# Edge layer 3 of a four-layer graph network: another order of work, products moved to ScalarE, comparison matrices stored and loaded

### What does this kernel compute?

```python
msg_s = (s_n @ Ws_src)[src] + (s_n @ Ws_dst)[dst]
msg_v = einsum('ncx,cd->ndx', v_n, Wv_src)[src] + einsum('ncx,cd->ndx', v_n, Wv_dst)[dst]
y0, y1 = rsh[:, 0], rsh[:, 1:4]                       # e0 and the edge's vector
w1 = rbf @ W_rbf
m1_s, m1_v = _cg_tp(msg_s, msg_v, y0, y1, w1[...])    # s*y0, v.y1, s*y1, v*y0, v x y1, weighted
a = leaky_relu((m1_s @ W_alpha).reshape(e, H, AS_), 0.2)
a = sum(a * alpha_dot, -1)
amax = segment_max(a, dst)
ex = exp(a - amax[dst]); den = segment_sum(ex, dst); alpha = ex / den[dst]
val_s = m1_s @ Ws_val
val_v = einsum('ecx,cd->edx', m1_v, Wv_val) * sigmoid(val_s @ Wg)[..., None]
m2_s, m2_v = _cg_tp(sigmoid(val_s), val_v, y0, y1, w2...)
h = concatenate([m2_s @ Ws_vlin, einsum('ecx,cd->edx', m2_v, Wv_vlin)])   # by head
agg = segment_sum(alpha * h, dst)
out = node + concatenate([agg_s @ Wps, agg_v @ Wpv])
```

### What was edited?

In edge layer 0 ScalarE's queue now also stores every step's comparison matrices to memory (`sels`), and edge layer 3 loads them into four buffers instead of loading the destinations and comparing. In edge layer 3 the e0 products of the second messages go from VectorE to ScalarE, column by column with the edge value as a per-partition scale; the exponentials are made a second time on ScalarE, eight times wide, so that one VectorE product over 384 elements takes the place of three over 128. `ve`, `c1`, `c2` and `dot` get a second buffer. The order of stages changes on all engines: `make_first` is split in two, `weigh` moves before `maxima`, TensorE makes the radial weights inside the first map after two tiles of it, and ScalarE's gates, exponentials and e0 products stand between its copies of transposes. TensorE's loop body goes from 2 to 4 steps.

```diff
         sp.dma_start(self.drow[p][:, :], row.to_broadcast([P, STEP + 2])).then_inc(sig[f"dst_loaded{p}"], 16)
+
+    def load_sel(self, sp, t, p4):
+
+        reach(sp, self.sig["summed"], SUB * t - 3 * SUB)
+        sp.dma_start(self.sel[p4][:, :, :].rearrange("p j e -> p (j e)"), self.pr.sels[bass.ds(t * P, P), :]).then_inc(
+            self.sig[f"sel_loaded{p4}"], 16)
+
+    def store_sel(self, act, t, p):
+
+        reach(act, self.sig["sel_made"], t + 1)
+        act.dma_start(self.pr.sels[bass.ds(t * P, P), :], self.sel[p][:, :, :].rearrange("p j e -> p (j e)")).then_inc(
+            self.sig[f"sel_stored{p}"], 16)
...
-    def make_sel(self, dve, t, p):
+    def make_sel(self, dve, t, p, kept=False):
 
         sig, pr = self.sig, self.pr
+        if kept:
+            reach(dve, sig[f"sel_stored{p}"], dma_count(t - 2, p, 16))
...
-            rolled(act, T, [(silu, 0)] + [(copies, 1)] * cross + [(take_both, 2, 1), (take_scalars, 2)])
+            rolled(act, T, [(silu, 0)] + [(copies, 1)] * cross + [(take_both, 2, 1), (take_scalars, 2)] + [(lambda t, p: ec.store_sel(act, t, p), 3)] * keep_sel)
+            if keep_sel:
+                for p in range(2):
+                    act.wait_ge(sig[f"sel_stored{p}"], 16 * (T // 2))
...
-                           (lambda t, p: load_mask(t, p % 2), 3), (lambda t, p: ec.load_dst(sp, t, p % 2), 4),
+                           (lambda t, p: load_mask(t, p % 2), 3), (lambda t, p: ec.load_sel(sp, t, p), 3),
...
-            def logits_values(t, p):
-                reach(pe, sig["messages"], t + 1)
...
+            def logits_and_weights(t, p):
+
+                u, q = t - 1, 1 - p
...
+                    if maps and k < SUB:
+                        turn(k, msg1[q], base + k)
+                    if maps and k:
                         j, m = SUB - k, turned[(k - 1) % 2]
                         reach(pe, sig["turn_taken"], base + k)
                         pe.matmul(a_ps[:, j, 0:n_a], m[:, 0:P], w[:, c_a:c_a + n_a], start=True, stop=True)
                         pe.matmul(a_ps[:, j, n_a:n_a + NS], m[:, P:2 * P], w[:, c_v:c_v + NS], start=True, stop=True)
                         mm = pe.matmul(tail_ps[:, j, :], m[:, 2 * P:3 * P], w[:, c_v + NS:c_v + P], start=True, stop=True)
                         mm.then_inc(sig["mapped"], 1)
+                    if k == 2 and present(t, T):
+                        weights(t, p)
...
-                    reach(pe, sig["sel_made"], t)
+                    reach(pe, sig[f"sel_loaded{(p4 - 1) % 4}"], dma_count(t - 1, (p4 - 1) % 4, 16, 4))
...
-            rolled(pe, T, [(turn_top, 4), (lambda t, p: heads_and_sums(t, p, (0, 1)), 4, 1), (turn_logits, 3),
-                           (lambda t, p: heads_and_sums(t, p, (2, 3)), 4, 1), (logits_values, 2), (weights, 1)])
+            rolled(pe, T, [(lambda t, p: turn_top(t, p % 2), 4), (lambda t, p: heads_and_sums(t, p, (0, 1, 2)), 4, 1),
+                           (lambda t, p: turn_logits(t, p % 2), 3), (lambda t, p: heads_and_sums(t, p, (3,)), 4, 1),
+                           (lambda t, p: logits_and_weights(t, p % 2), 1, 1)], 4)
...
-                act.activation(weighted[p][:, :, D:width], below[:, :, :], ACT.Exp).then_inc(sig["ex"], 1)
+                act.activation(weighted[p][:, :, D:width], below[:, :, :], ACT.Exp)
+                reach(act, sig["weighted"], t)
+                act.activation(ex_of_vectors[:, :, :], below[:, :, :].rearrange("p j h -> p (j h)").unsqueeze(2).to_broadcast([P, lanes, 8]),
+                               ACT.Exp).then_inc(sig["ex"], 1)
+
+            def open_gates(t, p):
+
+                reach(act, sig["relu"], t + 1)
+                reach(act, sig["second_scaled"], t)
+                act.activation(half_tanh[:, :, :], a_ps[:, :, NS:D], ACT.Tanh, scale=0.5).then_inc(sig["values_taken"], 1)
+                reach(act, sig["values"], t - 1)
+                reach(act, sig["values_taken"], t + 1)
+                act.activation(gates[p][:, :, :], half_tanh[:, :, NS:96], ACT.Identity, bias=half_col[:, 0:1], scale=0.5).then_inc(
+                    sig["gates"], 1)
+
+            def second_and_sums(t, p):
+
+                u, q = t - 1, 1 - p
+                for k in range(-1, SUB):
+                    if present(u, T) and k + 1 < SUB:
+                        take(k + 1, tiles_before_second(u, T))
+                    if present(t - 2, T) and k >= 0:
+                        ec.take_out(act, t - 2, p, k)
+                    if k == 0 and present(t, T):
+                        open_gates(t, p)
+                    if k == 1 and present(u, T):
+                        exponentials(u, q)
 
...
+            def scalars_of_second(t, p):
+                reach(act, sig["values_taken"], t + 1)
+                reach(act, sig["mapped"], tiles_before_second(t - 2, T) + SUB)
+                act.activation(scalars(msg2[p]), half_tanh[:, :, 0:NS], ACT.Identity, bias=half_col[:, 0:1], scale=0.5)
+                for j in range(SUB):
+                    col = half_e0[:, bass.ds(t * SUB + j, 1)]
+                    act.activation(msg2[p][:, j, 0:NS], half_tanh[:, j, 0:NS], ACT.Identity, bias=col, scale=col)
+
+            def vectors_of_second(t, p):
+                reach(act, sig["values"], t + 1)
+                for j in range(SUB):
+                    ins = act.activation(scaled(msg2[p])[:, j, :, :], opened[:, j, :, :], ACT.Copy,
+                                         scale=pr.edge4[:, bass.ds(t * (SUB * 6) + 6 * j, 1)])
+                ins.then_inc(sig["second_scaled"], 1)
+
+            def first_and_second(t, p):
+
+                u, q = t - 1, 1 - p
+                for k in range(SUB):
+                    if present(t, T):
+                        take(k, tiles_before_first(t))
+                    if k == 0 and present(u, T):
+                        scalars_of_second(u, q)
+                    if k == 2 and present(u, T):
+                        vectors_of_second(u, q)
...
-                reach(act, sig["sigmoids"], t)
-                act.activation(half_tanh[:, :, :], a_ps[:, :, NS:D], ACT.Tanh, scale=0.5).then_inc(sig["tanh"], 1)
-                act.activation(values[p][:, :, HEADS + NS:HEADS + P], tail_ps[:, :, :], ACT.Copy).then_inc(sig["values_taken"], 1)
-                reach(act, sig["tanh"], t + 1)
-
-                reach(act, sig["mapped"], tiles_before_second(t - 2, T) + SUB)
-                act.activation(gates[p][:, :, :], half_tanh[:, :, NS:96], ACT.Identity, bias=half_col[:, 0:1], scale=0.5)
-                act.activation(scalars(msg2[p]), half_tanh[:, :, 0:NS], ACT.Identity, bias=half_col[:, 0:1], scale=0.5).then_inc(
-                    sig["sigmoids"], 1)
+                act.activation(values[p][:, :, HEADS + NS:HEADS + P], tail_ps[:, :, :], ACT.Copy).then_inc(sig["tail_taken"], 1)
...
-            rolled(act, T, [(take_second, 4, 1), (exponentials, 4), (take_sides, 4), (take_first, 2), (gate, 2)])
+            act.wait_ge(sig["half_e0"], 1)
+            rolled(act, T, [(second_and_sums, 3, 2), (take_sides, 4), (first_and_second, 2, 1), (take_values, 2)])
...
-            def make_first(t, p):
-                a, b, m = ec.rows_in[0][p], ec.rows_in[1][p], msg1[p]
+            def open_rows(t, p):
+                a, b = ec.rows_in[0][p], ec.rows_in[1][p]
                 ec.gathered(dve, t, p)
                 reach(dve, sig["messages"], t)
-                reach(dve, sig["messages2"], t - 1)
...
+            def make_first(t, p):
+                m, v = msg1[p], rows[:, :, NS:D].rearrange("p j (i c) -> p j i c", i=3)
                 reach(dve, sig["ve1"], t + 1)
...
-                m, v = msg2[p], opened[:, :, :, :]
-                dve.tensor_tensor(scaled(m), v, e_of(t, 0, 1).to_broadcast([P, SUB, 3, NV]), ALU.mult)
-                dve.tensor_tensor(m[:, :, 0:NS], scalars(m), e_0(t, NS), ALU.mult)
+                m = msg2[p]
...
-                for i in range(3):
-                    ins = dve.tensor_tensor(by_head(weighted[p][:, :, NS + NV * i:NS + NV * (i + 1)]), by_head(e_h[:, :, i, :]),
-                                            e.to_broadcast([P, SUB, HEADS, 8]), ALU.mult)
-                ins.then_inc(sig["weighted"], 1)
-
-            rolled(dve, T, [(make_logits, 3), (subtract_top, 4), (open_values, 3), (maxima, 3), (make_second, 3),
-                            (lambda t, p: ec.make_sel(dve, t, p), 4), (weigh, 4), (make_first, 1)])
+                dve.tensor_tensor(weighted[p][:, :, NS:D].rearrange("p j (i c) -> p j i c", i=3), e_h[:, :, :, :],
+                                  ex_of_vectors[:, :, :].rearrange("p (j h) k -> p j (h k)", j=SUB).unsqueeze(2).to_broadcast(
+                                      [P, SUB, 3, NV]), ALU.mult).then_inc(sig["weighted"], 1)
+
+            rolled(dve, T, [(open_rows, 1), (make_logits, 3), (subtract_top, 4), (open_values, 3), (weigh, 4), (maxima, 3), (make_second, 3),
+                            (make_first, 1)])
```

(89 more changed lines are left out.)

14 lines of the change are left out of this document (6 added, 8 removed).

### Where does the old version spend its time?

The page is one execution under the profiler, slowest core; times in us unless marked ns, Lnnn a source line. Parts: engine busy times, 40 slices in busy tenths (PEclk is TensorE's granted clock), DMA queues, the critical chain, the costliest instruction groups (busy, mean ns, idle before and its releaser), DMA issues. The chain is left out here.

```text
span 6884.6 us, 142378 instructions
## 1 busy us (share of the span) xinstructions
PE 5237.4 (76%) x33666; PEld 4871.9 (71%) x33666; DVE 5031.1 (73%) x17401; ACT 3595.1 (52%) x9222; POOL 4023.8 (58%) x4009
## 2 busy tenths in 40 slices
PE   3445999844458887999999666648888888886777
PEld 3445999834447776999888655548888888885776
DVE  2114888679977664776677599968888888886787
ACT  0002555468864445998455389953444444443555
POOL 5765555477756665776666466645454445442776
PEclk6557999955579998999999889877788888887777
DMA  7774555478865554887555489952232232232666
GB/s 141 124 128 112 150 150 150 124 209 233 234 167 150 150 149 129 230 229 204 146 160 153 115 245 266 264 167 77 77 79 78 78 78 78 77 78 61 184 194 179
DMA packets 835187, 1031.91 MB, mean 150 GB/s; under 512 B 239251, under 2 KB 544036, under 8 KB 834990
## 3 DMA queue, kind: packets, MB, share of 16 engines
q1 hardware_dynamic: 637454, 700.88, 36.0%
q0 software_dynamic: 183552, 298.16, 18.5%
q10 hardware_dynamic: 14112, 32.12, 1.6%
HBM read 632.17 MB, written 398.48 MB: 150 GB/s over the span
## 5 line engine op out<-in xcount | busy, mean ns | idle before, releaser
L475 POOL DMA_INDIRECT n_s_rows<-sums,n_s_idx x1568 | 1594.2, 1017 | 667.1 <-issue 450.9
L380 POOL DMA_INDIRECT l_e_g<-table_a,l_e_gidx x1176 | 1170.9, 996 | 1269.4 <-DVE l_rows L1985 600.1
L1893 ACT ACTIVATE l_turned<-l_turn_ps 128x384 f32<-128x384 f32 x784 | 365.7, 490 | 819.1 <-PE l_turn_ps L1793 817.7
L410 ACT ACTIVATE l_e_out<-l_e_sums 128x192 f32<-128x192 f32 (+3 forms) x1568 | 479.3, 312 | 411.7 <-PE l_e_sums L848 147.9
L1793 PE MATMUL l_turn_ps<-ident,l_msg 128*128 128x128 f32 x2352 | 435.7, 316 | 209.3 <-DVE l_msg L2009 203.3
L665 PEld LDWEIGHTS l_m_ps<-l_w,l_turned 128*128 128x128 f32 x3920 | 521.8, 191 | 51.9 <-ACT l_turned L713 48.9
L713 ACT ACTIVATE l_turned<-l_turn_ps 128x384 f32<-128x384 f32 (+1 forms) x784 | 322.9, 436 | 447.8 <-PE l_turn_ps L658 446.8
L665 PE MATMUL l_m_ps<-l_w,l_turned 128*128 128x96 f32 (+2 forms) x3920 | 553.7, 272 | 3.1 <-ACT l_turned L713 0.9
L380 POOL DMA_INDIRECT l_e_g<-table_x,l_e_gidx x392 | 394.6, 1007 | 230.9 <-DMA l_e_gidx<-in_edge_index 124.4
L380 POOL DMA_INDIRECT l_e_g<-table_c,l_e_gidx x392 | 433.4, 1106 | 131.2 <-issue 130.9
L1793 PEld LDWEIGHTS l_turn_ps<-ident,l_msg 128*128 128x128 f32 x2352 | 338.6, 178 | 219.3 <-issue 203.2
(11 more groups left out here) (280 smaller groups left out, 17066.8 us busy)
## 6 DMA issues: line engine op xcount, KB each, us to landing
l_e_drow<-in_dst_rows SPq DMA_DIRECT2D x392, 257.0 KB, 3.8
table_x<-n_x SPq DMA_DIRECT2D x196, 320.0 KB
n_x<-table_x SPq DMA_DIRECT2D x196, 320.0 KB
table_a<-n_f SPq DMA_DIRECT2D x196, 320.0 KB
sums<-l_e_out SPq DMA_DIRECT2D x98, 384.0 KB
sums<-l_e_out SPq DMA_DIRECT2D x98, 328.0 KB
sums<-l_e_out SPq DMA_DIRECT2D x98, 324.0 KB
table_a<-p_h ACTq DMA_DIRECT2D x98, 320.0 KB
```

Of the source, the lines that this page charges most:

```text
L380: pool.indirect_dma_start(out=self.rows_in[k][p][:, j, 0:D], out_offset=None, in_=table, in_offset=bass.IndirectOffsetOnAxis(ap=self.gathe ...
L410: act.activation(self.out[p][:, j, 0:self.width], self.o_ps[k % 2][:, 0:self.width], ACT.Copy).then_inc(self.sig["out_ready"], 1)
L475: pool.indirect_dma_start(out=self.rows[p][:, j, :], out_offset=None, in_=self.sums, in_offset=bass.IndirectOffsetOnAxis(ap=self.idx[p][:, ...
L1893: act.activation(turned[k % 2][:, :], turn_ps[k % 2][:, 0:3 * P], ACT.Copy).then_inc(sig["turn_taken"], 1)
```

### What were the times without the change?

| | |
|---|---|
| time, median of 3 | 6887.14 us |
| profiled execution's own time | 6886.36 us |
| its span | 6884.6 us |
| TensorE (PE) busy | 5237.4 us, 76% |
| VectorE (DVE) busy | 5031.1 us, 73% |
| GpSimd (POOL) busy | 4023.8 us, 58% |
| ScalarE (ACT) busy | 3595.1 us, 52% |
| mean granted clock of TensorE | 0.828 of full speed |
| memory traffic | 150 GB/s over the span |

### What was predicted before the run?

Edge layer 3 was taken as bound by VectorE at the high clock and TensorE at the low; 3.3 us off each of 98 steps saves 323 us, the store costs under 20, giving 6560 us, range 6430 to 6720.

### Did it help?

The kernel now needs 5.0% more time.

The changed kernel takes 7228.95 us (median of 4 runs, 7217.01 to 7239.48) against 6885.08 us before (median of 4; the 6887.14 above is the median of the first three): a ratio of 1.0498, 95% interval 1.0478 to 1.0517. It is 344 us slower.

A forecast was written before the change was run, and what follows sets the result against it.

The forecast's parts named there:

- TensorE gets work while the weighing runs: Edge layer 3: the new order was to give TensorE work during the weighing; no size of its own.
- the radial weights, issued amid the first map: Edge layer 3: made while VectorE has maxima and second messages, against VectorE's 35.2 us idle for them in the stretch.
- The operations taken off VectorE: Edge layer 3: comparison and two e0 products, 1.6 us per step, 157 us over 98 steps if nothing else moves.
- 12.7 us of work per step: Edge layer 3: VectorE's work left in each step after the three operations are taken off it.
- the second step that failed: Edge layer 3: denser TensorE work holds the clock high, for 323 us saved; some 170 us if it stays mixed.
- 13.5 us per step: Edge layer 3: step time with 12.7 us of VectorE work at 94% busy, 3.3 us less per step.
- ScalarE's added operations: Edge layer 3: could hold TensorE up at clock 0.66; with edge layer 0 delayed, 6970 us; slower had chance 0.05.
- The store in edge layer 0: Edge layer 0: replaces no work there, TensorE bounds it, VectorE has 14% to spare; counted under 20 us.

### Why was the prediction wrong?

The forecast was 6560 us, 325 us faster; the kernel came out 344 us slower, at 7228.95 us against 6885.08. Every step of edge layer 3 grew from 17.07 to 20.44 us.

**The main cause is the place of the maxima in VectorE's order.** The change puts `weigh` ahead of `maxima`. TensorE may not start the first map of a step before the maxima's first scan has read the logits: its code waits for that, and the map writes into the same PSUM tile. In the old order that scan was done before TensorE needed it, and no wait for it shows in the trace; in the new one it stands behind the weighing, which itself waits for TensorE's heads. So TensorE stands idle for 94.5 us over 34 steps, 2.8 us each, then makes two tiles and the radial weights, while VectorE waits for those for 208.9/34 = 6.1 us, against 0.9 before. Put back ahead of the weighing, with all the rest of the change in place, the maxima brought the kernel to 6786.15 us, 1.3% faster than before. Moved behind the weighing (and behind the two stages ahead of it) in the kernel before, with nothing else changed, they took it from 6874 to 7271 us.

**The step that failed** was that TensorE gets work while the weighing runs, and that the radial weights, issued amid the first map, are made while VectorE has its maxima and second messages to do. The work was put there in the list, but the first map's wait on the scan was not read along with the list. So TensorE had nothing for 2.8 us per step, VectorE had only the second messages and some preparation while the map ran, and its wait for the weights grew sevenfold instead of ending. The wait stands in the function that the change rewrites, beside the ones on the values.

**The operations taken off VectorE were sized rightly.** The forecast left VectorE 12.7 us of work per step; the trace after has 217.36/344 x 20.44 = 12.9. (It took a step before as 16.8 us, by a count of 41 starts in 688 us; from the first start to the last it is 17.07.) They could save nothing in a step that VectorE did not fill any more: it was busy 85% before and 63% after.

**The clock was the second step that failed.** The forecast let its time hang on TensorE being packed denser and so holding the high clock. It was not denser: 78% busy against 86% before, and the clock 0.79 against 0.82. In the changed kernel the granted clock is 1.00 during the 2.6 us idle gap and 0.56 in the 7.7 us behind it, so the work that VectorE waits for runs near the lower level. With that wait filled by transposes that nobody reads the kernel took 7043.5 us in one run, with the clock at 0.90: some 185 of the lost microseconds came back with the clock. Nor did fewer waits alone bring it back. With the maxima first, making the radial weights one tile earlier ended VectorE's wait for them (86.0 to 9.4 us in the same stretch) and raised TensorE's busy share from 82 to 88%, while the clock fell from 0.93 to 0.82: 6815 us, no gain over 6786. The higher share is no denser work, since the step had grown from 16.13 to 16.65 us and the same matmuls take longer at a lower clock. What mattered there was a gap of 1.13 us at the start of each step, in which TensorE waits for a copy on ScalarE. The change itself opened it: before, the radial weights stood at that place and covered the copy. Filled with 0.94 us of transposes, it left the clock at 1.00, the step at 14.37 us and the kernel at 6617 us, 3.7% faster than before. So the forecast's 13.5 us per step was missed by 0.9 us, and its range was met, with the scan in its old place, the weights one tile earlier and the clock held; no run held the clock throughout with the scan in its new place.

The Trainium skill, "TensorE: Matmul & The Clock Gate", section "What's actually happening", says that "the default state is throttled, and activity releases the throttle". By that rule an idle TensorE makes its next work slow, and useless work in its place helps; the runs agree, with a clock of 0.90 against 0.79 where the wait for the scan was filled, and 1.00 against 0.82 where the other gap was.

**ScalarE's added operations were not why it ended slower.** The forecast named them, with 6970 us, as the way to that. But with all of them in place and the maxima put back the kernel took 6786.15 us. They do delay the second copy of the first map: with the maxima first TensorE waits up to 0.8 us for it. Moved out of the way, with the maxima first, they cut VectorE's wait for the radial weights from 2.0 to 0.9 us per step, and the time stayed at 6800 us against 6786. The clock fell from 0.93 to 0.84 with it, the likely reason, which no run tests in this order.

**The store in edge layer 0 costs nothing that shows**, as forecast: TensorE is busy 171.42 of 172 us there with the store and 171.92 without, and the kernels with the store begin the last pass over the edges at 4629.6 to 4662.8 us, the one before at 4638.9.

What stays open: why the clock was 0.93 in one order and 0.82 to 0.84 in two others that idle less. The filled gap shows that this gap decides it in one of them. It does not decide alone: with the weights two tiles into the map the same gap was followed by a full clock in 20 of 42 steps. Whether the length of a gap or TensorE's whole work around it counts was not told apart, since the filling changes both; and the gap was not filled with the weights two tiles in.

### What carries over to other kernels?

When stages are put into another order, list for each engine the semaphores that every stage waits for, and look up where in the new order each is given; a stage that hands back a shared PSUM tile belongs ahead of any stage that waits for the engine which needs that tile. Ask too what the moved work had been covering where it stood. Removing a wait is worth what it does to the whole step: read the granted clock beside busy share and waits, since a TensorE that is busier at a lower clock has gained nothing. Where a short wait of TensorE can't be removed, filling it with unread transposes is a cheap test of whether the clock is what is being paid.

### What did the runs show of the hardware?

A gap of 1.13 us on TensorE, once in a step of 16.65 us, was followed by about 6 us at a granted clock of 0.50; seven transposes in the gap (0.94 us) kept it at 1.00. In another order of the same work, with steps of 16.13 us, a gap of the same length was followed by a full clock in 20 of 42 steps. The same matmul for the radial weights (128x224) took 587 ns on average where TensorE had idled 2.8 us two tiles before it, and 372 ns where 14 transposes cut that idle time to 1.1 us. Four 128x64 activations with a per-partition scale and bias took 1.42 us together on ScalarE.
